# Four graph passes with other shares of matrix products and gathered rows: 72 and 112 node ranges for 64 and 128

### What does this kernel compute?

```python
def _sage(z, src, dst, Wl, bl, Wr, n_nodes):
    msg = z[src]
    agg = jax.ops.segment_sum(msg, dst, num_segments=n_nodes)
    cnt = jax.ops.segment_sum(jnp.ones((src.shape[0], 1), z.dtype), dst, num_segments=n_nodes)
    mean = agg / jnp.maximum(cnt, 1.0)
    return mean @ Wl.T + bl + z @ Wr.T
...
z = x @ enc_W.T + enc_b
z = jax.nn.relu(_bn(_sage(z, src, dst, Wl0, bl0, Wr0, n), g0, b0))   # 128 -> 256
z = jax.nn.relu(_bn(_sage(z, src, dst, Wl1, bl1, Wr1, n), g1, b1))   # 256 -> 256
z = jax.nn.relu(_bn(_sage(z, src, dst, Wl2, bl2, Wr2, n), g2, b2))   # 256 -> 256
z = _sage(z, src, dst, Wl3, bl3, Wr3, n)                             # 256 -> 128
z = z @ dec_W.T + dec_b
```

### Which lines change?

The 256-feature passes take 72 windows from the matrix and gather 95 groups (64 and 101 before). The 128-feature passes take 112 windows and gather 72 groups (128 and 64 before). Each pass still has two halves of 49 steps, of 36 windows (1,152 columns for each of two feature halves) and of 56 windows (1,792 columns). The 2,304 columns of the wide passes need four and a half PSUM banks; products are cut at bank borders, so that a step has 18 products in place of 12. The build counts 112 windows, 496 tiles, in place of 128 windows, 528 tiles. The wide passes reserve no PSUM for the encoder. The pass of layer L1 keeps its 64 windows.

```diff
--- before.py
+++ after.py
@@ -63,8 +63,9 @@
 
 NARROW = 32
 MOST_TILES = 16
-WIDE_WINDOWS = GATE_WINDOWS = 64
-SLIM_WINDOWS = 128
+GATE_WINDOWS = 64
+WIDE_WINDOWS = 72
+SLIM_WINDOWS = 112
 DENSE_WINDOWS = max(WIDE_WINDOWS, GATE_WINDOWS, SLIM_WINDOWS)
 HOT_CUTS = hot_cuts()
 DENSE_TILES = HOT_CUTS[-1]
@@ -80,7 +81,6 @@
 SUPER_COLS = SUPER_WINDOWS * NARROW
 STEPS = SUPERS * BLOCKS
 GATE_STREAM = 4
-SAGE_COLS = 2048
 PARTS = 3
 SLOT_ROWS = 2 * SLOTS + 1
 HOT_WIN = 64
@@ -1319,13 +1319,14 @@
     A, G = width // P, GROUP_TILES
     hot_groups = HOT_CUTS[hot_windows] // G
     cold_groups = GROUPS - hot_groups
-    super_cols = SAGE_COLS // A
-    super_windows = super_cols // NARROW
-    supers = hot_windows // super_windows
+    supers = 2
+    super_windows = hot_windows // supers
+    super_cols = super_windows * NARROW
+    sage_cols = A * super_cols
     steps = supers * BLOCKS
     words = super_cols + PARTS * width
     stream = 4 if A == 2 else 5
-    per_part = 8 // A
+    per_part = 8 if A == 1 else 4
     add_parts = super_windows // per_part
     span = cold_groups - add_parts - 1
     steps_in = [[n for n in range(steps) if n * span // steps == j] for j in range(cold_groups)]
@@ -1333,7 +1334,7 @@
     last_group = [(BLOCKS * (u + 1) - 1) * span // steps for u in range(supers)]
     slot_uses = [len(range(h, cold_groups, RING)) for h in range(RING)]
     fresh = own["outs"][0] is not aggs[0]
-    assert supers * super_windows == hot_windows and all(len(i) <= 1 for i in own_in) and sum(map(len, own_in)) == BLOCKS
+    assert supers * super_windows == hot_windows and add_parts * per_part == super_windows and all(len(i) <= 1 for i in own_in) and sum(map(len, own_in)) == BLOCKS
     assert all(b - a >= add_parts for a, b in zip(last_group, last_group[1:]))
     with Scope(nc, name) as s:
         rows = s.sb("rows", [P, RING, G, PARTS * width], BF16)
@@ -1343,15 +1344,15 @@
         ring_words = stream * words // 2
         counts_ring, table_ring = (room[:, 0:ring_words].bitcast(dt).rearrange("p (k w) -> p k w", k=stream) for dt in (F16, BF16))
         if A == 2:
-            kept = room[:, ring_words:ring_words + SAGE_COLS]
-            rel_half = room[:, ring_words + SAGE_COLS:ring_words + SAGE_COLS + cold_groups * G // 2].bitcast(F16)
+            kept = room[:, ring_words:ring_words + sage_cols]
+            rel_half = room[:, ring_words + sage_cols:ring_words + sage_cols + cold_groups * G // 2].bitcast(F16)
         else:
-            kept = s.sb("kept", [P, SAGE_COLS])[:]
+            kept = s.sb("kept", [P, sage_cols])[:]
             rel_half = s.sb("rel_half", [P, cold_groups * G], F16)[:]
         sums = s.ps("sums", [P, 2, 512])
         own_ps = s.ps("own", [P, 512])
-        encoded_ps = s.ps("encoded", [P, 512])
-        dense_ps = s.ps("dense", [P, SAGE_COLS])
+        encoded_ps = s.ps("encoded", [P, 512]) if own["enc"] is not None else None
+        dense_ps = s.ps("dense", [P, -(-sage_cols // 512) * 512])
         gathered = gathers.sems
         halved, hot_made, summed, scaled, added = (s.sem(n) for n in ("halved", "hot_made", "summed", "scaled", "added"))
         streamed = [s.sem(f"streamed{k}") for k in range(stream)]
@@ -1411,7 +1412,7 @@
                 if u > 0:
                     act.wait_ge(dense_added, u * super_windows * A)
                 act.wait_ge(stepped, (u + 1) * BLOCKS)
-                nc.scalar.activation(kept, dense_ps[:], ACT.Copy).then_inc(dense_kept, 1)
+                nc.scalar.activation(kept, dense_ps[:, 0:sage_cols], ACT.Copy).then_inc(dense_kept, 1)
 
             for j in range(cold_groups):
                 for i in own_in[j]:
@@ -1447,12 +1448,18 @@
                     pe.wait_ge(dense_kept, u)
                 pe.wait_ge(streamed[k], 32 * (n // stream + 1))
                 for a in range(A):
+                    first, end = a * super_cols, (a + 1) * super_cols
+                    cuts = [first, *range((first // 512 + 1) * 512, end, 512), end]
                     for part in range(PARTS):
                         from_table = super_cols + part * width + a * P
-                        for at in range(0, super_cols, 512):
-                            ins = nc.tensor.matmul(dense_ps[:, a * super_cols + at:a * super_cols + at + 512],
-                                                   table_ring[:, k, from_table:from_table + P], counts_ring[:, k, at:at + 512],
-                                                   start=(b == 0 and part == 0), stop=(b == BLOCKS - 1 and part == PARTS - 1))
+                        for at, to in zip(cuts, cuts[1:]):
+                            shares = at % 512 > 0 or (to % 512 > 0 and to < sage_cols)
+
+                            ins = nc.tensor.matmul(dense_ps[:, at:to], table_ring[:, k, from_table:from_table + P],
+                                                   counts_ring[:, k, at - first:to - first],
+                                                   start=(b == 0 and part == 0 and at % 512 == 0),
+                                                   stop=(b == BLOCKS - 1 and part == PARTS - 1),
+                                                   skip_group_check=shares)
                 ins.then_inc(stepped, 1)
 
             if own["enc"] is not None:
```

### What did one profiled run look like?

How to read it: one execution, slowest core, us unless ns; L and a number is a source line. 1 busy time by engine, 2 the same in 40 slices (tenths; PEclk the granted TensorE clock), 3 DMA queues, 4 the chain that set the end, 5 groups by cost and what they waited for, 6 DMA issues and landing times. The chain is left out here.

```text
span 5833.1 us, 77518 instructions
## 1 busy us (share of the span) xinstructions
PE 4021.3 (69%) x23942; PEld 2616.1 (45%) x23985; DVE 2938.9 (50%) x9159; ACT 1225.4 (21%) x2543; POOL 3057.2 (52%) x2984
## 2 busy tenths in 40 slices
PE   6996888888876767631100388658887488875885
PEld 2445666666655444421100244435555355553443
DVE  7994555555555656556656423343333433333234
ACT  0472222222223334331100200020000200002112
POOL 0006666666635657456366555416666166662554
PEclk9997777777887989865555699878998789986996
DMA  2372111111113434211111377437776367764773
GB/s 81 103 219 80 46 47 47 46 47 48 46 49 87 99 83 100 53 41 44 42 51 44 107 211 217 126 107 209 212 209 181 110 204 214 208 183 132 225 217 108
DMA packets 437337, 682.88 MB, mean 117 GB/s; under 512 B 67536, under 2 KB 298042, under 8 KB 436278
## 3 DMA queue, kind: packets, MB, share of 16 engines
q1 hardware_dynamic: 310198, 366.12, 20.6%
q0 software_dynamic: 126848, 313.13, 19.7%
HBM read 579.41 MB, written 99.58 MB: 116 GB/s over the span
## 5 line engine op out<-in xcount | busy, mean ns | idle before, releaser
L1387 POOL DMA_INDIRECT pass_rows<-table_sage,src_idx x1320 | 1294.6, 981 | 990.9 <-issue 323.0
L820 POOL DMA_INDIRECT pass_rows<-table_tensor,src_idx x784 | 781.4, 997 | 414.5 <-issue 205.2
L1512 DVE TENSOR_TENSOR pass_scaled_sums<-pass_sums_ps,rc 128x128 f32<-128x128 f32 x532 | 136.1, 287 | 1311.2 <-PE pass_sums_ps L1477 742.7
L1453 PE MATMUL pass_dense_ps<-x 128*128 128x512 f16 x2352 | 605.1, 412 | 74.7 <-DMA x<-table_sage 60.7
L1477 PE MATMUL pass_sums_ps<-pass_hot,pass_rows 128*128 128x128 bf16 x6384 | 465.3, 228 | 180.0 <-issue 179.4
L1453 PE MATMUL pass_dense_ps<-rb 128*128 128x512 f16 x2352 | 540.4, 387 | 30.2 <-DMA rb<-table_sage 30.2
L1017 POOL DMA_INDIRECT pass_rows<-table_gate,src_idx x404 | 424.0, 1050 | 249.0 <-issue 108.6
L1477 PEld LDWEIGHTS pass_sums_ps<-pass_hot,pass_rows 128*128 128x128 bf16 x6384 | 413.6, 102 | 266.3 <-issue 198.9
L2124 POOL DMA_INDIRECT sort_rows<-table_sort,slot_idx x392 | 384.2, 980 | 266.1 <-issue 111.6
L892 PE MATMUL pass_sums_ps<-pass_hot,pass_prod_a 128*128 128x128 f32 x1568 | 393.0, 341 | 187.3 <-issue 97.0
L2141 PE MATMUL sort_turned_ps<-ident,sort_out 128*128 128x128 f32 x98 | 46.5, 475 | 543.3 <-DVE sort_out L2203 385.7
(11 more groups left out here) (307 smaller groups left out, 6816.4 us busy)
## 6 DMA issues: line engine op xcount, KB each, us to landing
rb<-dense SPq DMA_DIRECT2D x196, 512.0 KB
x<-dense SPq DMA_DIRECT2D x196, 256.0 KB
x<-table_sage SPq DMA_DIRECT2D x196, 192.0 KB
dense<-ra SPq DMA_DIRECT2D x8, 3136.0 KB, 13.2
dense<-rb SPq DMA_DIRECT2D x8, 3136.0 KB
pass_counts<-dense SPq DMA_DIRECT2D x98, 256.0 KB
pass_rows<-table_sage,src_idx POOLq DMA_INDIRECT x1320
rb<-table_sage SPq DMA_DIRECT2D x196, 96.0 KB
```

The lines of the kernel that those rows point to most:

```text
L820: nc.gpsimd.indirect_dma_start(rows[:, h, t, :], None, table, bass.IndirectOffsetOnAxis(ap=idx[:, at:at + 1], axis=0)).then_inc(gathered[h ...
L1387: nc.gpsimd.indirect_dma_start(rows[:, h, t, :], None, table, bass.IndirectOffsetOnAxis(ap=idx[:, at:at + 1], axis=0)).then_inc(gathered[h ...
L1453: ins = nc.tensor.matmul(dense_ps[:, a * super_cols + at:a * super_cols + at + 512], table_ring[:, k, from_table:from_table + P], counts_r ...
```

### What were the times without the change?

| what | us |
|---|---|
| median of 3 runs | 5844.67 |
| lowest and highest | 5825.83, 5855.09 |
| profiled execution, its own time | 5834.97 |
| its span in the profile | 5833.1 |
| TensorE busy | 4021.3 (69%) |
| VectorE busy | 2938.9 (50%) |
| GpSimd busy | 3057.2 (52%) |
| ScalarE busy | 1225.4 (21%) |

### Faster or slower?

Change in run time: +0.31%.

The changed kernel takes 5858.15 us (median of 27 runs, 5836.93 to 5868.49), the kernel before 5838.33 us (27 runs beside them). The ratio is 1.0031, with a 95% interval of 1.0023 to 1.0039: slower by some 20 us, where 41 us less was forecast. The profiled executions have spans of 5863.0 and 5833.1 us.

A forecast was written before the change was run, and what follows sets the result against it. VectorE was taken to pace the build, TensorE the 128-feature passes, and TensorE with gathers close behind the 256-feature passes. Terms of -27 (build), -44 (128-feature) and +30 us (256-feature) gave -41 us, 5804 us, range 5760 to 5860 us.

The forecast's parts named there:

- The build, predicted at -27 us: Build, paced by VectorE at 0.855 us a tile with no idle time: 528 to 496 tiles takes away 27 us.
- The 128-feature passes, predicted at -22 us each: Two 128-feature passes: 34 us saved on columns, 6 us added by gathers, 28 us less; counted as 22 near the gathers' floor.
- TensorE paces them: 128-feature passes: TensorE, busy 418 of 540 us against GpSimd's 265, sets their length, since GpSimd waits 3.19 us for sums.
- The price of 5.0 us for a group: 128-feature passes: 72 groups of four gathers at 0.95 + 0.30 us make a floor of 360 us, which gets near.
- The 34 us a pass for the columns: 128-feature passes: an eighth fewer columns saves 0.34 us on each of 98 matrix steps, 34 us.
- The 256-feature passes, predicted at +15 us each: 256-feature passes: 25 us more where TensorE paces, 30 us saved where gathers pace; counted as 15 us more each.
- 18 products in a step would cost no more than their columns: 256-feature passes: 18 products for 12 in a matrix step cost only by columns, as 24 products in 1.58 us suggest.
- The strongest way to the other side: Wide passes stall on added products, narrow passes run into gathers and give back half: about 5880 us; slower by over 0.5%: 0.16.
- The stalls from more products: 256-feature passes: 888 net additional TensorE products bring stalls between instructions, some 40 us more a pass than counted.

### Why was the prediction wrong?

The forecast was 41 us less: 27 us from the build, 44 us from the two 128-feature passes (less matrix work, more gathers), and 30 us lost in the two 256-feature passes. The kernel got 20 us slower.

**The main cause of the outcome.** The 128-feature passes gather eight groups more than before, and each group costs about 5 us. These two passes grew by 45.2 and 36.7 us (37 and 38 us as a mean of three kernels that share them), 4.7 to 5.1 us for each group more; its four gathers take GpSimd 4 x (0.95 + 0.30) = 5.0 us. Columns of matrix products, which were to pay for this, are nearly free there. The four combinations of columns and groups show it, each with the first and the last pass:

| | 64 groups | 72 groups |
|---|---|---|
| 2,048 columns | 450.6, 442.1 us | 494.2, 481.3 us |
| 1,792 columns | 446.8, 439.9 us | 495.8, 478.8 us |

Down a column of this table an eighth of TensorE's columns is worth -4 to +2 us, which one trace doesn't resolve; along a row eight groups are worth 39 to 49 us. Leaving out one gather of four with TensorE's work unchanged took 83 and 68 us off these passes, and 102 and 101 us off the 256-feature ones. At that price, 0.95 to 1.16 us for a gather, the 32 gathers more account for 30 to 37 us of a pass; what else a group costs was not measured apart.

**The build, predicted at -27 us: right, the last few us by luck.** 32 tiles fewer moved the first gather of the passes from 3330.6 to 3303.2 us, 27.4 us earlier. It was counted as VectorE's busy time alone, which fell by 18.8 us; 5.2 us are idle time of VectorE that went too, and the rest is in neither.

**The 128-feature passes, predicted at -22 us each: wrong in sign, +45.2 and +36.7 us.** The step that failed is "TensorE paces them", from which it followed that fewer columns shorten the pass. It was read from a busy time of 418 of 540 us, from GpSimd's 265, and from one wait of GpSimd of 3.19 us for the sums. Three things were wrong in it.

- GpSimd's records hold 0.95 us of a gather and not the 0.30 us of issue behind each, so it was taken for half idle; with them the 256 gathers fill 320 of the 431 us from first to last. The stretch of 540 us also ran 88 us past the end of the pass, in which the pass had nothing left to gather.
- The wait for the sums was no exception: GpSimd waited for them in 55 of the 64 groups, 115 us in all. But it doesn't say that the sums waited for columns. TensorE was busy for 354 of 452 us of the pass and stood still for the rest, 58.5 us of it waiting for VectorE, and such waits take up a change of columns.
- The price of 5.0 us for a group was in the prediction, but as a floor that would be reached only at 360 us, where it is a term that adds.

The 34 us a pass for the columns were the mis-sized term: left out of the kernel before, the same columns gave 4 and 2 us by the trace, and 5 to 20 us for both passes by the time of the kernel.

**The 256-feature passes, predicted at +15 us each: wrong in sign, -13.3 and -12.8 us.** It is the same step. The extra columns were to cost 34 us a pass; with them taken out again and all else kept, the passes shortened by 1 and 4 us. That 18 products in a step would cost no more than their columns was not put to the test by itself: with 15 the pass was hardly shorter. Six groups fewer should then have given 6 x 5 = 30 us, or 26 us at the 1.07 us that a gather left out saved there, and gave 13. What took the rest was not tried: steps are spread over fewer groups, and each half is added in nine parts in place of eight.

**The strongest way to the other side was half right.** Its time was 5880 us. It had the 128-feature passes run into their gathers and give back half of their gain; they lost all of it and 82 us in the two. The stalls from more products, 40 us more for each 256-feature pass, did not come.

**The clock was not the cause.** The granted clock of the first pass fell from 0.92 to 0.84 of full speed, between its levels of 1.2 and 2.4 GHz, as TensorE stood still for 134 us of the pass in place of 98. With the columns put back it rose to 0.88, and the pass took 494.2 us against 495.8. The Trainium skill, page "TensorE: Matmul & The Clock Gate", section "HAM oscillation — how this bites in real kernels", says that waits between bursts of products throttle the clock again, and that the products after a wait then start slow and cost time. The trace agrees with the first, 0.92 to 0.84 with more waiting. The second leaves no mark on the length of this pass, which was the same within 2 us at 0.84 and at 0.88.

**What stays open.** By which chain a gather's cost gets into the pass is not shown. GpSimd itself doesn't fill it: a group takes 6.6 us (478 us for 72) where its gathers take 5.0 us, and GpSimd waits for the sums in 54 of 72 groups, 122 us in all. It is not the number of slots: with six in place of four the first pass took 497.7 us. What the trace shows is that TensorE's signals come late while gathers follow each other without a pause: sums recorded as over at 3398.47 us released two engines at 3401.7 us. Such lateness over 1 us came in 79 of 90 groups of the second pass, but in 4 of 88 when each group had three gathers. It reaches TensorE again through VectorE: TensorE waited for VectorE for 82.7 us in the first pass, 58.5 us before the change, 78.2 us with the columns put back and 56.1 us with three gathers. The number of late signals isn't the whole of it, though: with an eighth of the columns left out of the kernel before, they rose from 5 to 19 of 59 groups, and the pass took 446.8 us against 450.6. Whether TensorE itself is slowed or only its signal is held was not told apart.

### What carries over to other kernels?

Where two engines hand work to each other in a ring, a busy share near 80% on one of them doesn't name the pacer. Price both units, here a group of gathers and a step of products, by their whole period (record and issue gap), and ask which count changes. Before trading one unit for the other, change each count alone: two cheap kernels, one with an eighth of the columns left out and one with a gather left out, would have shown that a gathered group costs some 5 us and an eighth of the columns next to nothing. And when an engine waits for another, ask what that one waits for before it is called the pacer.

### What was not expected of the hardware?

- TensorE's semaphore signals came behind the recorded end of the product that carries them (an end that the profile models), in the groups where GpSimd's gathers ran back to back: by 3.2 us at the median of the 26 late groups of the first pass, by some 4 us at that of the 79 of the second. In the profile it shows as idle time of VectorE and GpSimd with a releaser that has nothing to do with them: for GpSimd 99.1 us in 73 waits of the second pass, 9.4 us in 6 with three gathers in a group.
- A gather of 128 rows, recorded at 0.95 us with 0.30 us of issue behind it, saved 0.95 to 1.16 us when left out of a 128-feature pass and 1.07 us out of a 256-feature pass, although the rows of the latter have twice the bytes.
